# Loading the final rows behind the second edge pass, and a last stage that works in units of four tiles

**Profile.** The page is one execution under the profiler, slowest core; times in us unless marked ns, Lnnn a source line. Parts: engine busy times, 40 slices in busy tenths (PEclk is TensorE's granted clock), DMA queues, the critical chain, the costliest instruction groups (busy, mean ns, idle before and its releaser), DMA issues. The chain is left out here.

```text
span 4737.2 us, 99087 instructions
## 1 busy us (share of the span) xinstructions
PE 3363.0 (71%) x23829; PEld 3041.1 (64%) x24188; DVE 3163.5 (67%) x9159; ACT 1964.7 (41%) x4219; POOL 3273.5 (69%) x3467
## 2 busy tenths in 40 slices
PE   5566666666666666666656888888888888888886
PEld 3455555556565555655655777777777777777775
DVE  6356666666666666666582777777777777777776
ACT  3233333333333333333464444444444444444443
POOL 1377777777777777777254777777777777777771
PEclk8778888888878888788676899999999999999997
DMA  7756555655656555555526555555555555555554
GB/s 217 222 166 170 166 168 167 168 168 166 169 168 168 168 167 168 167 168 168 130 60 126 121 118 118 120 119 119 116 120 119 120 118 121 120 120 118 120 117 123
DMA packets 907660, 681.13 MB, mean 144 GB/s; under 512 B 436509, under 2 KB 751250, under 8 KB 907283
## 3 DMA queue, kind: packets, MB, share of 16 engines
q1 hardware_dynamic: 774475, 349.61, 28.8%
q0 software_dynamic: 133120, 330.78, 27.1%
HBM read 628.06 MB, written 51.80 MB: 144 GB/s over the span
## 5 line engine op out<-in xcount | busy, mean ns | idle before, releaser
L627 POOL DMA_INDIRECT ARENA<-hs_table,ARENA x1664 | 1585.7, 953 | 518.8 <-issue 487.3
L627 POOL DMA_INDIRECT ARENA<-qv_table,ARENA x1664 | 1576.4, 947 | 515.2 <-issue 486.3
L711 PE MATMUL banks<-ARENA 128*128 128x128 f32 x9984 | 1524.2, 310 | 501.9 <-ACT SUM L773 389.9
L711 PEld LDWEIGHTS banks<-ARENA 128*128 128x128 f32 x9984 | 1382.4, 219 | 582.8 <-issue 581.5
L871 DVE TENSOR_TENSOR ARENA<-ARENA,banks 128x512 f32<-128x512 f32 (+1 forms) x832 | 785.0, 944 | 3.1 <-issue 1.0
L744 ACT ACTIVATE ARENA<-banks 128x512 f32<-128x512 f32 (+1 forms) x832 | 494.4, 594 | 647.4 <-PE banks L648 261.6
L840 DVE TENSOR_TENSOR ARENA<-ARENA,banks 128x512 f32<-128x512 f32 x416 | 285.8, 687 | 712.0 <-DMA ARENA<-qv_table,ARENA 618.3
L773 ACT ACTIVATE SUM<-banks,b_v 128x512 f32 x416 | 286.3, 688 | 1032.4 <-DVE ARENA L884 1026.2
L664 PE MATMUL banks<-ARENA 128*128 128x132 f32 x3328 | 644.0, 327 | 0.0
L657 PEld LDWEIGHTS banks<-ARENA 128*128 128x128 f32 x3328 | 571.8, 244 | 57.2 <-issue 23.3
L657 PE MATMUL banks<-ARENA 128*128 128x128 f32 x3328 | 566.5, 327 | 31.8 <-DVE ARENA L840 10.6
(11 more groups left out here) (182 smaller groups left out, 3280.9 us busy)
## 6 DMA issues: line engine op xcount, KB each, us to landing
ARENA<-ks_table SPq DMA_DIRECT2D x1664, 64.0 KB
ARENA<-in_xe_T SPq DMA_DIRECT2D x416, 256.0 KB
ARENA<-qv_table,ARENA POOLq DMA_INDIRECT x1664
ARENA<-flag_table SPq DMA_DIRECT2D x416, 64.0 KB
ARENA<-hs_table,ARENA POOLq DMA_INDIRECT x1664
ARENA<-ed_table SPq DMA_DIRECT2D x1664, 3.0 KB
qv_table<-ARENA SPq DMA_DIRECT2D x50, 256.0 KB, 4.2
ks_table<-ARENA SPq DMA_DIRECT2D x25, 512.0 KB, 4.3
```

The costliest lines, as they stand in the source:

```text
L627: pool.indirect_dma_start(out=ring[k][:, j * width:j * width + row], out_offset=None, in_=table, in_offset=bass.IndirectOffsetOnAxis(ap=in ...
L711: last = nc.tensor.matmul(at, tile(msg[r % 2], j * S + s), tile(onehot[r % 2], j), start=j == 0, stop=j == GT - 1, skip_group_check=True)
```

**Timings so far.**

| | us |
|---|---|
| time, median of three | 4735.41 |
| the profiled execution's own time | 4739.03 |
| its span | 4737.2 |
| last instruction of edge pass 1 starts (VectorE, L890) | 4688.80 |
| first instruction of the finish phase starts | 4690.93 |
| granted TensorE clock, mean of the span | 0.855 |

**Task.**

```python
h = jnp.maximum(_layernorm(x, axis=-1), 0.0)
x = x + _L0_gnn_ref(h, src, dst, ...)
h = jnp.maximum(_layernorm(x, axis=-1), 0.0)
x = x + _L1_gnn_ref(h, edge_attr_128, ..., src, dst)   # [12500, 128]
return x
```

**Change tried.** In edge pass 1, SyncE has a further step after its last loads: it fetches the residual rows into `X` in twelve pieces of nine tiles (the last piece is one tile), each as soon as the message of the last group that used that ring slot is made. The finish phase loads nothing. It no longer copies each tile of `SUM` to a staging tile with ScalarE; TensorE transposes straight from `SUM`, four tiles into one bank, over eight banks, and VectorE adds 128x512 at a time. Loops are written out. Stores go out after units 0, 1, 5, 9, 13, 17, 21 and 24 (before: five stores of 20 tiles each, the last of 17, and one of the last 84 rows).

```diff
+            s_back = sem(f"{name}_back") if layer == 1 else None
+            assert layer == 0 or (slot_width % D == 0 and slot_width * RING >= NT * D)
...
+                    def rows_for_finish(i):
+                        per = slot_width // D
+                        table = xh_table.rearrange("(t p) d -> p t d", p=P)
+                        for k in range(-(-NT // per)):
+                            ts = slice(k * per, min(NT, (k + 1) * per))
+                            done(sp, s_msg, i, k - RING)
+                            sp.dma_start(X[:, ts, :], table[:, ts, :]).then_inc(s_back, 16)
+                        sp.wait_ge(s_back, -(-NT // per) * 16)
+
                     def step_sp(i, valid):
                         if not valid(0):
+                            if layer == 1:
+                                rows_for_finish(i)
                             return
...
         def finish():
-            CH = 5
...
-                    for c in range(CH):
-                        ts = slice(c * per, (c + 1) * per)
-                        sp.dma_start(X[:, ts, :], table[:, ts, :]).then_inc(s_back[c], 16)
...
-                            nc.scalar.copy(stage[s], cols(SUM, (i * NS + s) * P, P)).then_inc(s_stage[s], 1)
...
-                            nc.tensor.transpose(psum[s][:, 0:P], stage[s], ident[:, :]).then_inc(s_T[s], 1)
...
-                            nc.vector.tensor_tensor(x, x, psum[s][:, 0:P], ALU.add).then_inc(s_added[s], 1)
...
+            Q, BANK = NT // GT, 8
+            ends = [q for q in range(Q) if q < 2 or q % 4 == 1 or q == Q - 1]
+            whole = n_nodes // P
+            x = lambda q: X[:, q * GT:(q + 1) * GT, :].rearrange("p t d -> p (t d)")
...
+                    for q in ends:
+                        end = min((q + 1) * GT, whole)
+                        sp.wait_ge(s_added, q + 1)
+                        if at < end:
+                            sp.dma_start(A["out"][at * P:end * P, :].rearrange("(t p) d -> p t d", p=P), X[:, at:end, :]).then_inc(s_stored, 16)
...
+                    for q in range(Q):
+                        if q >= BANK:
+                            pe.wait_ge(s_added, q - BANK + 1)
+                        for j in range(GT):
+                            t = q * GT + j
+                            last = nc.tensor.transpose(psum[q % BANK][:, j * P:(j + 1) * P], SUM[:, t * P:(t + 1) * P], ident[:, :])
+                        last.then_inc(s_T, 1)
...
+                    for q in range(Q):
+                        dve.wait_ge(s_T, q + 1)
+                        nc.vector.tensor_tensor(x(q), x(q), psum[q % BANK], ALU.add).then_inc(s_added, 1)
```

More of the change, by code:

```diff
@@ L1352, in finish @@
         def finish():
-            CH = 5
[L1356 to L1361, removed]
+            Q, BANK = NT // GT, 8
+            ends = [q for q in range(Q) if q < 2 or q % 4 == 1 or q == Q - 1]
+            s_T, s_added, s_stored = (sem(f"f_{x}") for x in ("T", "added", "stored"))
+            whole = n_nodes // P
+            x = lambda q: X[:, q * GT:(q + 1) * GT, :].rearrange("p t d -> p (t d)")
             with nc.Block() as block:
@@ L1364, in _ @@
                 def _(sp):
-                    table = xh_table.rearrange("(t p) d -> p t d", p=P)
-                    for c in range(CH):
-                        ts = slice(c * per, (c + 1) * per)
-                        sp.dma_start(X[:, ts, :], table[:, ts, :]).then_inc(s_back[c], 16)
[L1369 to L1374, removed]
+                    at, stores = 0, 0
@@ new lines, in _ @@
+                    for q in ends:
[3 more added lines that the diff above has]
+                            sp.dma_start(A["out"][at * P:end * P, :].rearrange("(t p) d -> p t d", p=P), X[:, at:end, :]).then_inc(s_stored, 16)
+                            stores += 1
+                        at = end
+                    if n_nodes % P:
+                        sp.dma_start(A["out"][whole * P:n_nodes, :], X[0:n_nodes % P, whole, :]).then_inc(s_stored, 16)
@@ L1375, in _ @@
                         stores += 1
-                        if c == CH - 1 and n_nodes % P:
-                            sp.dma_start(A["out"][end * P:n_nodes, :], X[0:n_nodes % P, end, :]).then_inc(s_stored, 16)
-                            stores += 1
                     sp.wait_ge(s_stored, stores * 16)
[L1381 to L1385, removed]
-                            nc.scalar.copy(stage[s], cols(SUM, (i * NS + s) * P, P)).then_inc(s_stage[s], 1)
-                    loop(act, NT // NS, step_act)
@@ L1389, in _ @@
                 @block.tensor
                 def _(pe):
[L1391 to L1394, removed]
-                            nc.tensor.transpose(psum[s][:, 0:P], stage[s], ident[:, :]).then_inc(s_T[s], 1)
-                    loop(pe, NT // NS, step_pe)
+                    for q in range(Q):
[5 more added lines that the diff above has]
+                        last.then_inc(s_T, 1)
```

**Forecast.** DMA was taken to bound the last 46 us: 21 us for the loads, less 2, 1.5 and 1, gives 16.5 us, taken as 16 for a lowered TensorE clock, so 4719.5 us, range 4712 to 4728.

**Effect.** New time over old: 0.9962, so close to no change.

The changed kernel takes 4718.33 us (median of seven runs, 4715.66 to 4720.01); the kernel before, in the same comparison, 4735.79 us (seven runs, 4730.89 to 4737.57). That is 17.5 us less, a ratio of 0.9962 with a 95% interval of 0.9953 to 0.9972: faster by 0.28 to 0.47%.

A forecast was written before the change was run, and what follows sets the result against it.

The forecast's parts named there:

- The loads are worth 21 us of the DMA stream: Last 46 us: 6.55 MB of loads share the DMA stream with the stores; at about 310 GB/s, removing them gains 21 us.
- The stores take 20.6 us, at 310 GB/s: Last 46 us: the 6.4 MB of stores remain in the DMA stream, 20.6 us at about 310 GB/s.
- The first store goes out 2 us later than the first load did: Finish phase: first store waits for four transposes and an add, until about 4693, 2 us later than the first load before.
- Small first stores leave the queue empty for 1 to 2 us: Finish phase: two small stores ahead of a unit-5 store may leave the queue empty 1 to 2 us; 1.5 us deducted.
- VectorE is not the limit: Finish phase: adds of 128x512 at 0.69 us each take 17 us for 25 units, under the stores' 20.6 us.
- TensorE at the slow clock would cost some 4 us: Finish phase: at the slow rate a unit takes 0.93 us, 25 units 23 us, costing some 4 us more.
- The loads crowd the last gathers, 1 us: Edge pass 1: the first few loads meet the last gathers, and all work behind would move by 1 us.
- The other side: Edge pass 1 and finish: gathers delayed 5 us or more, stores starved, ending at 4746 us; slower by over 0.2%: 0.04.
- 0.5 us had been taken off on top for the clock: Whole kernel: the summed saving of 16.5 us was lowered to 16 us for a lowered TensorE clock.

**Why the prediction was right, and where its terms were off.**

Main cause. Of the last 48.4 us of the kernel (the last stretch, from the last add of edge pass 1 to the end) 42.6 were one full DMA stream, 6.55 MB of loads and 6.4 MB of stores at about 304 GB/s, and the change took the loads out of it, into an earlier stretch where the DMA engines had been nearly idle (busy share 0.09 and 0.00 in the two stretches of 20 us behind the last gathers). The number that shows it: the new finish phase with the loads put back at its start took 4738.57 us, no less than before (ratio 1.0003, 0.9993 to 1.0012), while the early loads with the old finish phase alone took 4724.89 us, 11.2 us less than the kernel before, out of 17.5 us for the whole. The remaining 6 us come from the new finish phase, which counts only once the loads are gone: then the old hand-over of single tiles lets the first store out 5.1 us later and starves the stores now and then (166, 189, 198 and 183 GB/s in four of the stretches of 2 us). The chain of work does this and not the cut into stores: the whole change with the old five stores took 4717.11 us.

The prediction said 16 us saved, 4719.5 us, by this mechanism; 17.5 us and 4718.33 us were measured. Point by point:

- *The loads are worth 21 us of the DMA stream.* Nearly. The sum took 310 GB/s where the row that it rests on has 302, which would have given 21.7 us. From the rates in stretches of 2 us, data moved for 42.6 us before (4693.1 to 4735.7) and 23.7 us after (4691.4 to 4715.1). 6.4 MB at the 283 GB/s that the stores reach take 22.6 us, so the loads were worth 20.0 us.
- *The stores take 20.6 us, at 310 GB/s.* Too fast: 22.6 us at about 283. The mixed rate of the kernel before had been used for a stream of stores alone.
- *The first store goes out 2 us later than the first load did.* By issue 1.3 us (3.55 against 2.21 us after the last add of edge pass 1 began), by data almost nothing: a store's bytes show 0.9 us after its issue (4690.47 to 4691.4), the loads' stream, counted at its full rate, 2.1 us after (4691.01 to 4693.1).
- *Small first stores leave the queue empty for 1 to 2 us.* Right: 23.7 us of stream against 22.6 us at full rate is 1.1 us, seen as 180 and 227 GB/s from 4692 to 4696.
- *VectorE is not the limit.* Right: 25 adds ended 11.7 us before the span's end. It took 0.60 us a unit, not 0.69, when adds run back to back: 15.04 us for the 25, so the written-out code left no gap in them.
- *TensorE at the slow clock would cost some 4 us.* The condition is real, but it wasn't met in the trace of the change, where the clock stayed at 1.00 after 3.43 us of idleness. With the same finish phase, and the early loads held back until the gathers had landed, it began at 0.50, a unit took 0.88 us (0.93 predicted), and the last stretch was 31.3 us in place of 29.6. That is 1.7 us, less than 4: the prediction had all 25 units at the slow rate, and after seven of them, about 6 us, the clock was back at 1.00. The Trainium skill, "TensorE: Matmul & The Clock Gate", section "What's actually happening", says that the throttled state is the default and activity releases it; this trace agrees, at 0.50 after the gap and 1.00 after seven units.
- *The loads crowd the last gathers, 1 us.* Right in kind and somewhat small: the gathers' landing came 6.0 us after their issue against 4.3 before, and 3.9 with the loads held back. So 1.7 us.
- *The other side: the crowding and a starved store stream cost more than the loads give, 4746 us.* The crowding is 1.7 us and not 5, and the stores are starved for 1.1 us, at the slow clock for 2.4 (25.0 us of stream, with the loads held back).

The sum with measured terms: 20.0 less 0.15 (the start of the data: 4.3 us before, 4.45 us after, counted from the last add of edge pass 1) less 1.1 is 18.8 us in the last stretch; less 1.7 us for the gathers, 17.1 us, beside 17.5 us by the medians. The total missed by only 1.5 us, and that is in part luck, since errors cancelled: the loads' worth and the gathers' cost were set too favourably by 1.7 us together, the late start and the gap too unfavourably by 2.2 us together, and 0.5 us had been taken off on top for the clock.

Two things stay open. Holding the loads back until the gathers have landed took 4717.25 us, 1.1 us less than the change, which the spread of the runs (4715.66 to 4720.01 for the change) doesn't let one call a gain. And how often the last stretch runs at the slow clock isn't known, since each kernel has one trace; those of the experiments are of their slowest executions.

**What to carry to other kernels.**

Before making a last stage's arithmetic faster, look at the DMA column of its stretches: here, at a full share and a steady rate, faster arithmetic alone gave nothing (4738.57 us against 4736.12), bytes moved earlier gave 11.2 us, and the arithmetic counted again once they were gone. Where a stage loads what has been in device memory for long, look for an earlier stretch with an idle DMA and for buffers that come free there, but start behind the last transfer on the critical path: here the loads cost it 1.7 us by meeting it. (Held back until then, they no longer delayed it in the trace, but a gain in the kernel's time wasn't shown.) Judge such a change from the stretch that it touches; executions of one kernel here differ by 4 to 18 us, much of it in parts that no edit touched.

**What the runs showed of the hardware.**

- The rate of stores didn't change with their size. Without loads ahead of them they moved at 274 to 293 GB/s, in stores of 1.05 MB as of 1.3 MB. Behind a stream of loads they ran at 344 to 348 GB/s for 8 us in the kernel before (4716 to 4724) and at 336 to 348 for 8 us with the new finish phase and late loads (4724 to 4732), and then at 275 to 325 again. Why isn't known; no run isolates it. The Trainium skill, "DMA: Bandwidth & Descriptors", section "Where 436 GB/s comes from", puts the limit of transfers between device memory and SBUF at about 358 GB/s for a core; no stretch of 2 us in the last stretches exceeded that, though single ones of 0.2 us did (389 GB/s from 4694.0 to 4694.2 in the kernel before).
- A store's first bytes show 0.9 to 1.0 us after its issue in the four kernels whose finish phase has no loads. A stream of loads, counted at its full rate, begins 2.1 us after its first issue, in the kernel before (4691.01 to 4693.1) and with the new finish phase and late loads (4699.59 to 4701.7).
- The same 3.43 us of idle TensorE left its clock at 1.00 with the change and at 0.50 with the loads held back and with five stores, at a price of 1.7 us with the loads held back. With the loads put back into the new finish phase it was still 1.00 after them and fell to 0.50 about 1.4 us into the transposes. A single profile doesn't tell which a kernel gets.
